# Routing block by block inside the first layer's scan, and attention prepared beside the last block's routing

## The edit

Blocks 0 to 2 are now routed by VectorE inside the scan of the following block, one piece after each of its first three chunks (`route_begin`, `route_choice`, `route_counts`); ScalarE takes their exponentials and TensorE their ranks there. The hits of a tile are summed choice by choice, with no reduction over the one-hots, and the running counts go from block to block in `carry`. Only block 3 is routed after the layer, together with the one-hots, products and slots of all 16 tiles. The second meeting is gone: ScalarE rounds the attention's inputs and scales the tables, GpSimd takes the rest parts and rotates the first two queries, and TensorE multiplies them, all beside that routing. GpSimd no longer clears the sums; the first addition writes them. The scatters wait for the end of the routing and stand behind the two rotations in GpSimd's order.

```diff
         mo = xn1T[:].rearrange("p k t -> p (k t)").rearrange("p (n d) -> p n d", d=D)
         l1.close()
+
+        def route_work(b):
+
+            w = last_work[:] if b == NPASS - 1 else x1[:].rearrange("p c d -> p (c d)")
+            at, parts = 0, []
+            for n in (NC * E, NC * E, NC * 8, NC * 8, NC, NC):
+                parts.append(w[:, at:at + n])
+                at += n
...
+                jobs += [("rank", "act")] if it and c == NC - 1 else []
...
-            sp.wait_ge(rows_stored, 32 * NPASS)
-            for h in range(KVH):
-                sp.wait_ge(k_stored[h], 32 * NPASS)
-            sp.wait_ge(v_stored, 32 * NPASS)
-            for j in range(2):
-                some = slice(j * FEW * P, (j + 1) * FEW * P)
-                sp.dma_start(xn1_rows[j], scratch["xn1"][some].rearrange("(c p) d -> p c d", p=P)).then_inc(xn1_kept, 16)
-            sp.wait_ge(xn1_kept, 32)
-            meet(sp, MEET_R)
...
-            sp.dma_start(sinq, a["sin"]).then_inc(tables_loaded, 16)
-            load_wo(0)
+            load_tables(slice(0, BLK))
...
+            load_tables(slice(BLK, T))
+            sp.wait_ge(route_dve, N_ROUTE)
+            sp.sem_inc(sp_passed, 1)
+            load_wo(0)
...
+            def block_ranks(bk, b):
+
+                hits = lg[:, b * NC:(b + 1) * NC, :].rearrange("p c e -> p (c e)")
+                return [nc.tensor.matmul(bk[:, 0:NC * E], triu1, hits, start=True, stop=False),
+                        nc.tensor.matmul(bk[:, 0:NC * E], ones, route_work(b)[1].rearrange("p c e -> p (c e)"), start=False, stop=True)]
...
+                    if it and c == NC - 1:
+                        b = begin("rank")
+                        pe.wait_ge(route_dve, it * R_BLOCK)
+                        block_ranks(b, it - 1)[-1].then_inc(psum_ready, 1)
...
-            pe.wait_ge(route_dve, R_CUM)
-            for j in range(NT // 8):
-                some = slice(8 * j, 8 * j + 8)
-                nc.tensor.matmul(ps[j][:, :], triu1, msel[:, some, :].rearrange("p n e -> p (n e)"), start=True, stop=False)
-                last = nc.tensor.matmul(ps[j][:, :], ones, cum[:, some, :].rearrange("p n e -> p (n e)"), start=False, stop=True)
-            last.then_inc(route_psum, 1)
-            nc.tensor.matmul(ps[2][0:E, 0:P], cum[:, NT, :], ones, start=True, stop=True).then_inc(route_psum, 1)
-            pe.wait_ge(route_dve, R_TILES)
-            nc.tensor.matmul(ps[3][:, 0:E], tiles[:, :], triu1[0:E, 0:E], start=True, stop=True).then_inc(route_psum, 1)
-            nc.tensor.matmul(ps[4][0:E, 0:1], triu[0:E, 0:E], tiles[:, 0:1], start=True, stop=True).then_inc(route_psum, 1)
-            pe.wait_ge(route_dve, R_PAST)
-            nc.tensor.matmul(ps[5][0:1, 0:P], ones[0:E, 0:1], past[:, :], start=True, stop=True).then_inc(route_psum, 1)
-            meet(pe, MEET_R)
...
-            pe.wait_ge(tables_ready, 2)
             pe.wait_ge(wq_lo, 1)
-            pe.wait_ge(xn1_lo, NPASS)
+            pe.wait_ge(xn1_lo, 1)
             for i in range(HPP):
-                query(ps[RINGB[i]], i, 0)
+                query(ps[QB[i]], i, 0)
+
+            pe.wait_ge(route_dve, R_CUM)
+            nc.tensor.matmul(ps[6][0:E, 0:P], carry[:], ones, start=True, stop=True).then_inc(route_psum, 1)
+            block_ranks(ps[2], NPASS - 1)[-1].then_inc(route_psum, 1)
+            pe.wait_ge(route_dve, R_TILES)
+            nc.tensor.matmul(ps[7][:, 0:E], tiles[:, :], triu1[0:E, 0:E], start=True, stop=True).then_inc(route_psum, 1)
+            nc.tensor.matmul(ps[6][0:E, 2 * P:2 * P + 1], triu[0:E, 0:E], tiles[:, 0:1], start=True, stop=True).then_inc(route_psum, 1)
+            pe.wait_ge(route_dve, R_PAST)
+            nc.tensor.matmul(ps[6][0:1, P:2 * P], ones[0:E, 0:1], past[:, :], start=True, stop=True).then_inc(route_psum, 1)
+
+            pe.wait_ge(tables_ready, 4)
+            pe.wait_ge(xn1_lo, 2)
...
+            def route_exponents(b):
+
+                x = lg[:, b * NC:(b + 1) * NC, :]
+                act.wait_ge(route_dve, b * R_BLOCK + 2)
+                nc.scalar.activation(x, x, ACT.Exp).then_inc(route_exp, 1)
...
+                    if it and c == 1:
+                        route_exponents(it - 1)
...
+                    if it and c == NC - 1:
+                        take("rank", lg[:, (it - 1) * NC:it * NC, :].rearrange("p c e -> p (c e)"), ACT.Copy, cols=NC * E)
...
-            act.wait_ge(route_dve, R_LOGIT)
-            nc.scalar.activation(pr[:], pr[:], ACT.Exp).then_inc(route_exp, 1)
-            meet(act, MEET_R)
...
+            act.wait_ge(rows_stored, 32 * NPASS)
             for b in range(NPASS):
                 tok = slice(b * BLK, (b + 1) * BLK)
                 nc.scalar.activation(xn1h[:, :, tok], xn1T[:, :, tok], ACT.Copy).then_inc(xn1_hi, 1)
+            route_exponents(NPASS - 1)
...
             query_weights(0)
...
+            act.wait_ge(tables_loaded, 32)
+            scale_tables(slice(0, BLK))
+            nc.scalar.activation(identr[:], ident, ACT.Copy).then_inc(tables_ready, 1)
+            nc.scalar.activation(maskneg[:], triu1, ACT.Copy, scale=-1e30).then_inc(tables_ready, 1)
             for i in range(HPP):
                 act.wait_ge(q_made, i + 1)
                 if i:
                     act.wait_ge(q_ready, i)
-                query(ps[RINGB[i]])
+                query(ps[QB[i]])
...
-            meet(pool, MEET_R)
-
-            nc.gpsimd.memset(s1[:], 0.0).then_inc(tables_ready, 1)
-
+
+            for b in range(2):
+                tok = slice(b * BLK, (b + 1) * BLK)
+                pool.wait_ge(xn1_hi, b + 1)
+                nc.gpsimd.tensor_tensor(xn1l[:, :, tok], xn1T[:, :, tok], xn1h[:, :, tok].bitcast(F32), ALU.subtract).then_inc(xn1_lo, 1)
+            pool.wait_ge(wq_loaded, 16)
+            pool.wait_ge(wq_hi, 1)
+            nc.gpsimd.tensor_tensor(wql[:], wq[:], wqh[:].bitcast(F32), ALU.subtract).then_inc(wq_lo, 1)
+            for h in range(KVH):
+                pool.wait_ge(k_stored[h], 32 * NPASS)
+            pool.wait_ge(v_stored, 32 * NPASS)
+            pool.wait_ge(tables_ready, 2)
+            pool.wait_ge(xn1_lo, 2)
+            for i in range(HPP):
+                rotate(pool, nc.gpsimd, i, i, 0)
+
+            pool.wait_ge(route_dve, N_ROUTE)
...
+
+                most, x = route_work(b)[4], lg[:, b * NC:(b + 1) * NC, :]
+                if b < NPASS - 1:
+                    dve.wait_ge(rows_stored, 32 * (b + 1))
+                step(V.tensor_reduce(most, x, AX.X, ALU.max))
+                step(V.tensor_tensor(x, x, over_e(most), ALU.subtract))
+
+            def route_choice(b):
+
+                hot, sums, top, index, most, total = route_work(b)
+                tiles_b = slice(b * NC, (b + 1) * NC)
+                x = lg[:, tiles_b, :]
+                dve.wait_ge(route_exp, b + 1)
+                step(V.tensor_reduce(total, x, AX.X, ALU.add))
+                step(V.reciprocal(total, total))
+                step(V.tensor_tensor(x, x, over_e(total), ALU.mult))
+                for c in range(NC):
+                    ins = V.max(top[:, c, :], x[:, c, :])
+                step(ins)
+                for c in range(NC):
+                    ins = V.max_index(index[:, c, :], top[:, c, :], x[:, c, :])
+                step(ins)
+                step(V.tensor_copy(idxf[:, tiles_b, :], index[:, :, 0:TOP]))
+                step(V.tensor_reduce(total, top[:, :, 0:TOP], AX.X, ALU.add))
+                step(V.tensor_scalar(total, total, 1e-12, None, ALU.max))
+                step(V.reciprocal(total, total))
+                step(V.scalar_tensor_tensor(wts[:, tiles_b, :], top[:, :, 0:TOP], 0.5, total.unsqueeze(2).to_broadcast([P, NC, TOP]), ALU.mult, ALU.mult))
+
+            def route_counts(b):
+
+                hot, sums = route_work(b)[:2]
+                tiles_b = slice(b * NC, (b + 1) * NC)
+                hits = lg[:, tiles_b, :]
+                for k in range(TOP):
+                    at = idxf[:, tiles_b, k:k + 1].to_broadcast([P, NC, E])
+                    step(V.tensor_tensor(hot if k else hits, iota_e.unsqueeze(1).to_broadcast([P, NC, E]), at, ALU.is_equal))
+                    if k:
+                        step(V.tensor_tensor(hits, hits, hot, ALU.add))
+                if b:
+                    step(V.tensor_copy(sums[:, 0, :], carry[:]))
+                else:
+                    step(V.memset(sums[:, 0, :], 0.0))
+                for c in range(NC):
+                    step(V.tensor_tensor(sums[:, c + 1, :] if c + 1 < NC else carry[:], sums[:, c, :], hits[:, c, :], ALU.add))
 
             dve.wait_ge(cleared, 2)
...
+                    if it and c < NC - 1:
+                        (route_begin, route_choice, route_counts)[c](it - 1)
...
-            step(V.tensor_reduce(rmax[:], lg[:], AX.X, ALU.max))
-            step(V.tensor_tensor(pr[:], lg[:], over_e(rmax[:]), ALU.subtract))
-            assert n_route[0] == R_LOGIT
-            dve.wait_ge(route_exp, 1)
```

(177 more changed lines are left out.)

## What the kernel has to compute

```python
x = L0_attn_u
xn = _layernorm(x)
x = x + ssd_scan(xn) * _silu(quantised_ffn(xn))            # first layer
xn = _layernorm(x)
s = attention(xn, Wq, Wk, Wv, Wo)                          # rope, causal, softmax
probs = softmax(xn @ gate_weight.T)                        # 2048 x 64
top_v, top_i = top_k(probs, 4)
top_v = top_v / clip(top_v.sum(-1, keepdims=True), 1e-12)
moe = sum over the 4 experts of top_v * (silu(gate) * up @ w2.T)
x = x + s * _silu(moe)
```

## Baseline

| what | before |
|---|---|
| median of 3 runs | 2092.41 us (2089.46 to 2097.25) |
| profiled execution | 2087.15 us |
| its span | 2085.3 us |
| TensorE matmul busy | 1908.1 us (92%) |
| VectorE busy | 1383.5 us (66%) |
| ScalarE busy | 1026.4 us (49%) |
| GpSimd busy | 753.0 us (36%) |
| TensorE busy from 300 to 400 us | 98.34 of 100 us, clock 0.98 |
| TensorE busy from 430 to 460 us | 2.68 of 30 us, clock 0.60 |
| TensorE busy from 460 to 490 us | 7.51 of 30 us, clock 0.61 |
| TensorE busy from 600 to 800 us | 193.78 of 200 us, clock 0.99 |
| a VectorE subtraction of 128x512 in the attention (ptl) | 0.621 us, mean |

### One profiled run, no edit

How to read it: one execution, slowest core, us unless ns; L and a number is a source line. 1 busy time by engine, 2 the same in 40 slices (tenths; PEclk the granted TensorE clock), 3 DMA queues, 4 the chain that set the end, 5 groups by cost and what they waited for, 6 DMA issues and landing times. The chain is left out here.

```text
span 2085.3 us, 35208 instructions
## 1 busy us (share of the span) xinstructions
PE 1908.1 (92%) x12480; PEld 1681.0 (81%) x12480; DVE 1383.5 (66%) x3477; ACT 1026.4 (49%) x2082; POOL 753.0 (36%) x721
## 2 busy tenths in 40 slices
PE   6999999832889999999999999999999999998998
PEld 5778687611789988988998899889889988997887
DVE  6686767576766566756766676666567666756676
ACT  4363626221445555555555555555555555554444
POOL 1323323015722353243333333532433333336764
PEclk9999999966899999999999999999999999999999
DMA  7530402035232221142112113311121251111231
GB/s 277 184 132 1 132 25 97 21 121 184 102 91 69 66 75 51 55 131 73 44 52 76 46 48 115 92 46 53 57 73 44 64 145 45 49 49 36 62 112 45
DMA packets 125754, 168.87 MB, mean 81 GB/s; under 512 B 14848, under 2 KB 94480, under 8 KB 125072
## 3 DMA queue, kind: packets, MB, share of 16 engines
q1 hardware_dynamic: 112320, 132.92, 20.6%
q0 software_dynamic: 12448, 33.59, 4.7%
q10 hardware_dynamic: 816, 0.14, 0.1%
HBM read 101.58 MB, written 65.01 MB: 80 GB/s over the span
## 5 line engine op out<-in xcount | busy, mean ns | idle before, releaser
L1965 DVE TENSOR_TENSOR ptl<-score_banks,pth 128x512 fp32r<-128x512 f32 (+3 forms) x432 | 257.7, 621 | 233.1 <-ACT pth L1305 232.8
L1287 ACT ACTIVATE prob<-prob,negmax 128x128 f32<-128x128 f32 (+15 forms) x256 | 307.7, 1202 | 121.6 <-DVE prob L1918 120.8
L989 PE MATMUL bank<-pth,vh 128*128 128x256 f32 x1088 | 314.3, 289 | 24.6 <-DVE ptl L1965 24.0
L989 PE MATMUL bank<-pth,vl 128*128 128x256 f32 x1088 | 309.3, 284 | 0.0
L989 PE MATMUL bank<-ptl,vh 128*128 128x256 f32 x1088 | 308.8, 284 | 0.0
L936 PE MATMUL score_banks<-kh,qh 128*128 128x512 f32 (+3 forms) x640 | 271.1, 424 | 20.9 <-DVE prob L1918 13.0
L1305 ACT ACTIVATE pth<-score_banks 128x512 fp32r<-128x512 f32 (+3 forms) x432 | 221.1, 544 | 127.0 <-PE score_banks L975 123.2
L1918 DVE TENSOR_SCALAR_CACHE_REDUCE prob<-score_banks,negmax 128x512 f32<-128x512 f32 (+3 forms) x384 | 248.8, 648 | 44.8 <-PE score_banks L938 12.9
L1495 POOL DMA_DIRECT2D scratch_slot_y<-ym x128 | 71.0, 555 | 546.7 <-ACT ym L1341 536.3
L989 PEld LDWEIGHTS bank<-pth,vh 128*128 128x128 f32 x1088 | 206.4, 190 | 36.1 <-issue 26.6
L936 PE MATMUL score_banks<-kh,ql 128*128 128x512 f32 (+3 forms) x640 | 234.7, 367 | 0.0
(11 more groups left out here) (383 smaller groups left out, 4195.8 us busy)
## 6 DMA issues: line engine op xcount, KB each, us to landing
w1T<-in_L_ffn_gate_up_proj SPq DMA_DIRECT2D x128, 192.0 KB, 2.5
scratch_slot_x<-zero SPq DMA_DIRECT2D x64, 256.0 KB, 2.1
xr<-scratch_slot_x SPq DMA_DIRECT2D x128, 128.0 KB, 3.1
scratch_slot_y<-ym POOLq DMA_DIRECT2D x128, 128.0 KB, 3.0
w2T<-in_L_ffn_down_proj SPq DMA_DIRECT2D x128, 96.0 KB, 2.4
scratch_khi<-khi SPq DMA_DIRECT2D x16, 256.0 KB, 2.8
scratch_klo<-klo SPq DMA_DIRECT2D x16, 256.0 KB, 2.4
scratch_vhi<-vhi SPq DMA_DIRECT2D x4, 1024.0 KB, 5.5
```

The lines of the kernel that those rows point to most:

```text
L989: last = nc.tensor.matmul(ps[OB][:, 0:HPP * P], v[:, b, :], pt[:, b].rearrange("p i q -> p (i q)"), start=(b == 0 and x == 0), stop=(b == ...
L1287: nc.scalar.activation(row, row, ACT.Exp, bias=negmax[:, w % 2:w % 2 + 1], scale=-1.0, accum_out=rowsum[:, t % 4, i:i + 1]).then_inc(p_rea ...
L1965: V.tensor_tensor(ptl[:, at, i, :], turn_bank(w, g)[:, 0:n * P].rearrange("p (b q) -> p b q", q=P), pth[:, at, i, :].bitcast(F32), ALU.sub ...
```

## On the chip

The kernel needs nearly the same time, 0.34% less.

| | before | after |
|---|---|---|
| median | 2092.41 us | 2087.38 us (2081.54 to 2089.97) |
| profiled execution, its span | 2087.15, 2085.3 us | 2087.54, 2085.7 us |
| last logits copied | 434.59 us | 443.53 us |
| list of experts ready (end of routing) | 486.59 us | 486.85 us |
| first scatter issued | 490.40 us | 487.15 us |

The ratio of the times is 0.9966, 95% interval 0.9952 to 0.998: 5 us are gained by the medians, 7 us by the ratio. The two profiled executions are no pair to read the gain from at their ends: the first expert tile comes 5.9 us earlier after the change, and what follows it took 6.3 us longer (1510.0 us against 1503.7).

A forecast was written before the change was run, and what follows sets the result against it. The prediction took the routing and the scatters behind it to set the time between the layers. Scatters 23 us earlier, less 4 us contention and 3 us routing in the scan, gave 16 us: 2076 us, between 2065 and 2087.

The forecast's parts named there:

- The direction: Whole kernel: predicted faster by over 0.5% with chance 0.73, within 0.5% 0.23, slower 0.04.
- the chain: Between the two layers: last logits, VectorE's routing alone, then GpSimd's 64 scatters, on which the first expert tile waits.
- GpSimd's work beside the routing: Behind the first layer: GpSimd rounds and rotates while VectorE routes, slowing VectorE; 4 us taken off the gain.
- the scatters, not the queries, arrive last: At the first expert tile: attention starts some 40 us earlier, scatters about 23 us; only the 23 us count.
- the two costs it took off: Subtracted from the 23 us: 4 us for GpSimd working beside VectorE's routing, 3 us for routing put into the scan.
- the routing needs some 33 us by itself: Between the layers: the routing left after the last logits was estimated at 33 us instead of 51.8.
- the routing inside the scan: In the first layer's scan: routing mostly fits idle time; with the two rank products it costs 3 us more.
- clearing the sums: Before the first scatter: no longer clearing the sums lets the scatters begin nearly 4 us earlier, within the 23 us.
- The strongest way to the other side: Slower case: routing delays the scan 8 us in each of three blocks, contention costs 10 us; about 2103 us.

## Review

### Why the prediction was wrong

It forecast 2076 us, a gain of 16 us in the range 2065 to 2087; measured were 2087.38 us, a gain of 5 us by the medians. The direction and the chain were right; two terms of the sum were too small, GpSimd's work beside the routing above all, and what follows the first expert tile had no term.

**The main cause of the outcome.** The time is set by the end of the 64 scatters, which wait for the whole routing, and the routing ended no earlier than before: the list of experts was ready at 486.85 us, against 486.59 us. Two costs of the change held it there: GpSimd's rotations made the routing behind the layer 9.0 us longer than it takes without them, and the first layer ended 8.9 us later in the profiled pair. That the attention starts 24.1 us earlier is lost again at the first expert tile, where TensorE waits 20.3 us instead of 2.7 us. With half of the scatters left out the changed kernel took 2064.32 us, 21.6 us less than with all of them, and the kernel before gained nothing by the same cut (ratio 0.9997).

**Right: the scatters, not the queries, arrive last, so the attention waits longer at the first expert tile.** The prediction counted only the earlier start of the scatters, and that is the right rule; it put that start 23 us earlier, 16 us after the two costs it took off, and it came 3.25 us earlier (487.15 against 490.40 us), for the two mis-sized costs below. Missed: the attention's start came 24 us earlier, not 40. Its first scores were ready at 472.3 us, but VectorE moves them only behind the routing, at 487.1 us.

**Right: the routing needs some 33 us by itself.** With the two query rotations taken off GpSimd and put behind the routing on VectorE, the stretch from the copy of the last logits to the end of the list took 34.3 us, against an estimate of 33; before the change it had been 52.0 us.

**Mis-sized: GpSimd's work beside the routing, 4 us in the sum, cost 9.0 us by the rotations alone** (43.3 less 34.3 us). The prediction saw one subtraction of 1.80 us beside a GpSimd operation, set 0.62 us against it, and took off a lump. (The 0.62 us is a mean over four shapes; at 128x512 alone such a subtraction takes 0.69 us.) It should have counted the operations that meet the rotations, at up to one GpSimd operation (1.27 us) each: with the rotations beside them and then without, four running additions of 128x64 took 5.21 and 0.98 us, four one-hots of 128x1024 7.95 and 4.72 us, two operations of 64x128 with a constant 1.95 and 0.50 us. Another 0.7 us comes on top: a tiny clipping of 128x4 (a maximum with a constant) took 0.91 us beside GpSimd's subtraction for the weights, against 0.17 us in the scan, and 0.93 us with the rotations gone. In these rows a short operation pays most for its size: an addition of 0.224 us took 1.30 us. The Trainium skill, "SBUF — State Buffer", section "Who interferes with whom", states this as a lock: a VectorE instruction with two SBUF inputs contends with a GpSimd instruction that reads SBUF, and whichever issues first holds the shared ports for its whole length while the other waits. The trace agrees: 1.30 us beside operations of 1.27 us. GpSimd paid too: three steps of the second rotation took 1.94 to 2.12 us, against 1.27 us for the first. With the rotations on VectorE the kernel took 2076.10 us, 9.8 us less than the change as it stands, and TensorE's wait at the tile was 11.2 us.

**Mis-sized: the routing inside the scan, 3 us in the sum, went with 3.5 to 6.4 us.** In the last block it cost nothing: with the three pieces in its scan that block took 99.3 to 99.5 us, against 99.2 and 99.5 us without. TensorE's two rank products take 1.0 us of its time in each of three blocks. From block 0 to block 3 the layer took 307.3 to 307.5 us in four executions with the change, against 301.1 and 303.8 us in two without it. In block 2 the difference is 3.0 to 3.2 us: beside the products TensorE's granted clock was 0.95 there, instead of 0.97, and 0.02 of some 102 us is about 2 us (an estimate). Why the clock was lower in all four is not shown. Block 1 took 102.6 to 102.7 us, against 99.7 and 101.9 us, which differ by 2.2 us between themselves. In the profiled pair the first layer ended 8.9 us later; 2.7 us of that are there already at the end of block 0, which the change doesn't touch. Block 0 ended at 133.4 and 133.5 us in the two executions in which the granted clock of the first 100 us was 1.00, and at 135.2 to 137.3 us in the four in which it was 0.97 or 0.98.

**Right in size: clearing the sums.** The first scatter follows the list after 0.3 us, where it had been 3.8 us; this is the part of the earlier start that was kept. Not foreseen: the scatters themselves took 81.7 us from the first to the last, against 84.3 us. In the kernel before, the key and value loads were issued from 488.6 to 506.2 us, beside the first scatters, and the slowest of these (up to 2.03 us) stand there; after the change the last load was issued at 469.6 us. That this is the cause was not tested.

Up to the first expert tile the terms close: 8.7 us less routing, 3.5 us less clearing, 2.6 us faster scatters, 8.9 us later first layer, together 5.9 us earlier, as the two traces show (581.58 and 575.70 us).

**Not in the sum: the stretch behind the first expert tile.** From there to the end the four executions with the change took 1505.5 to 1510.0 us, and the two without it 1499.8 and 1503.7 us. The work is the same, some 10,130 matmuls, and TensorE was busy with them for 1444.6 to 1450.3 us, against 1438.4 and 1443.3 us. So they took 2 to 10 us longer there. The profiled pair had won 5.9 us at the tile, 8.6 us without the 2.7 us of block 0; by the medians 5.0 us are left at the end. Six executions do not show whether the change causes this, and no run here separates it.

**The strongest way to the other side** took 8 us of delay in each of three blocks and 10 us of contention. The contention came nearly in full, 9.0 us; the scan took 3.5 to 6.4 us in all three blocks together, not 24.

### What to carry to other kernels

When work is prepared beside a critical stretch of VectorE, look at which engine prepares it: GpSimd elementwise work there made VectorE's stretch 9.0 us longer, and doing the same rotations on VectorE afterwards was 9.8 us faster in all. Where two chains meet, here the attention and the scatters, look at who waits there before the change: TensorE already waited 2.7 us for the scattered rows, so no earlier start of the attention could gain anything by itself, and only an earlier end of the scatters counts. Compare two profiles first over a part that the change doesn't touch; here block 0 alone differed by 2.7 us.

### What the runs showed of the hardware

An indirect transfer of one tile's rows (128 rows of 1 KB) held GpSimd for 0.96 us in 49 of 64 lines, and the next began 0.30 us after it, so the 64 took 81.7 us with the attention running beside them. Each moves 128 KB, and the DMA engines were busy for 30% of the time from 487 to 568 us, so it was not the bytes that filled this time. A VectorE clipping of 128x4 (a maximum with a constant) took 0.91 us, against 0.17 us in the scan, beside one GpSimd subtraction, though it reads a single tensor: not only operations with two tensors were held back.
